# First layer of a four-layer graph network: who keeps the transposed adjacency, who compares the edges, and when the degrees' powers are taken

**Profiler page.** The page is one execution under the profiler, slowest core; times in us unless marked ns, Lnnn a source line. Parts: engine busy times, 40 slices in busy tenths (PEclk is TensorE's granted clock), DMA queues, the critical chain, the costliest instruction groups (busy, mean ns, idle before and its releaser), DMA issues.

```text
span 997.8 us, 18638 instructions
## 1 busy us (share of the span) xinstructions
PE 904.1 (91%) x5433; PEld 768.0 (77%) x5433; DVE 749.1 (75%) x2717; ACT 782.5 (78%) x1581; POOL 654.1 (66%) x560
## 2 busy tenths in 40 slices
PE   4777689999999999999999878499999999999997
PEld 3667568888888888888888677377777788777896
DVE  4798866666666666666689999488888788888885
ACT  3799787777777777777766579499989898898996
POOL 2477535655555656565666657388878888888896
PEclk9999999999999999999999979799999999999999
DMA  7240000000000000000000022000000100000000
GB/s 201 69 131 25 1 1 1 1 1 1 1 1 1 2 1 1 1 1 1 1 1 22 22 68 82 14 14 25 26 26 25 46 26 25 25 25 26 26 25 22
DMA packets 48139, 25.36 MB, mean 25 GB/s; under 512 B 2852, under 2 KB 47607, under 8 KB 48039
## 3 DMA queue, kind: packets, MB, share of 16 engines
q1 hardware_dynamic: 46768, 23.44, 8.3%
q10 hardware_dynamic: 1078, 0.53, 0.2%
q0 software_dynamic: 192, 0.20, 0.1%
HBM read 18.92 MB, written 4.19 MB: 23 GB/s over the span
## 4 chain that ended last, share of the span: by engine, by line
PE 46%; POOL 24%; ACT 10%; DVE 9%; issue 9%; SPq 1%; DMA 1%; POOLq 0%; DVEq 0%; ACTq 0%
POOL edges L396 11%; PE ps L1047 11%; PE ps L1049 11%; PE ps L1048 11%; POOL gT_all L389 6%; PE ps L1100 6%; POOL edges L389 5%; ACT work L733 3%; PE ps L1079 3%; DVE bn L426 2%; ACT hT_all L860 1%; ACT work L779 1%; POOL work L403 1%; DMA hT_all<-in_L_gnn_fc_w 1%; PE ps L1169 1%
## 5 line engine op out<-in xcount | busy, mean ns | idle before, releaser
L371 POOL TENSOR_TENSOR work<-hT_all,work 128x512 f32<-128x512 f32 x80 | 120.6, 1508 | 181.4 <-ACT work L825 181.4
L1047 PE MATMUL ps<-split,gru_w 128*128 128x512 f32 x480 | 197.4, 411 | 1.4 <-DVE split L574 1.4
L1049 PE MATMUL ps<-split,gru_w 128*128 128x512 f32 x480 | 190.1, 396 | 0.0
L1048 PE MATMUL ps<-split,gru_w 128*128 128x512 f32 x480 | 190.0, 396 | 0.0
L1169 PE MATMUL ps<-hT_all,edges 128*128 128x128 f32 x1024 | 141.1, 281 | 11.4 <-ACT edges L895 11.3
L1169 PEld LDWEIGHTS ps<-hT_all,edges 128*128 128x128 f32 x1024 | 125.4, 191 | 22.7 <-ACT edges L895 20.2
L396 POOL TENSOR_TENSOR edges<-edges,small 128x512 f32<-128x512 f32 x128 | 134.4, 1050 | 10.8 <-DVE small L654 10.8
L375 POOL TENSOR_TENSOR work<-work 128x512 f32<-128x512 f32 x80 | 129.1, 1614 | 6.3
L597 DVE SCALAR_TENSOR_TENSOR work<-ps,gate_b,work 128x512 f32<-128x512 f32 x80 | 60.0, 751 | 78.7 <-ACT work L817 78.5
L349 POOL TENSOR_TENSOR rstd<-ve,half 128x4 f32<-128x4 f32 x64 | 66.4, 1038 | 78.7 <-DVE ve L436 59.9
L649 DVE TENSOR_REDUCE small<-edges 128x4 f32<-128x512 f32 x128 | 86.8, 678 | 41.3 <-ACT edges L889 41.0
(11 more groups left out here) (166 smaller groups left out, 2275.5 us busy)
## 6 DMA issues: line engine op xcount, KB each, us to landing
gT_all<-in_adj SPq DMA_DIRECT2D x32, 256.0 KB, 2.9
x_all<-in_x SPq DMA_DIRECT2D x16, 256.0 KB, 3.3
work<-in_adj SPq DMA_DIRECT2D x16, 256.0 KB, 2.8
out_x<-x_all SPq DMA_DIRECT2D x16, 256.0 KB, 2.6
gru_w<-split SPq DMA_DIRECT2D x64, 4.0 KB
gru_w<-gru_w SPq DMA_DIRECT2D x64, 4.0 KB
hT_all<-in_L_gnn_fp_w ACTq DMA_DIRECT2D x1, 512.0 KB, 8.2
hT_all<-in_L_gnn_fc_w SPq DMA_DIRECT2D x1, 512.0 KB, 8.3
```

Of the source, the lines that this page charges most:

```text
L371: pool.tensor_tensor(flat(diff[:, b]), hT_all[:, g], flat(cand_n[:, b]), ALU.subtract).then_inc(c_d, 1)
L1047: pe.matmul(ps[:, bank], hi, split[:, b, src], start=start, stop=False)
L1048: pe.matmul(ps[:, bank], lo, split[:, b, src], start=False, stop=False)
L1049: return pe.matmul(ps[:, bank], hi, split[:, b, src + 1], start=False, stop=stop)
```

**Starting point.**

| what | value |
|---|---|
| time, median of 3 (lowest, highest) | 999.74 us (999.17, 1000.22) |
| profiled execution, its time and its span | 999.65 us, 997.8 us |
| busy over the span | PE 91%, DVE 75%, ACT 78%, POOL 66% |
| busy in 50 to 75 us, of 25 us | PE 18.0, DVE 22.7, ACT 24.8, POOL 19.8 |
| busy in 75 to 100 us, of 25 us | PE 19.3, DVE 21.9, ACT 23.8, POOL 19.4 |
| busy in 300 to 400 us, of 100 us | PE 100.0, DVE 64.7, ACT 74.0, POOL 56.4 |
| GpSimd's power of 128 x 4, mean over 64 | 1.04 us |
| GpSimd's tensor_scalar of 128 x 512 (layer 3's mask), median | 0.62 us |

**Computes.**

```python
h = relu(layernorm(x)); x = x + attention0(h, adj)   # layer 0
h = relu(layernorm(x)); x = x + gated(h, adj)        # layer 1, 5 recurrent steps
h = relu(layernorm(x)); x = x + gcn(h, adj)          # layer 2
h = relu(layernorm(x)); x = x + attention3(h, adj)   # layer 3, 8 heads

# layer 0: h = hidden @ W_w.T + W_b
e, f = h @ a1, h @ a2
u = mask * exp(e[:, :, None] + f[:, None, :] + a_b)  # mask is adj
h_prime = (u / sum(u, axis=2)) @ h
# layer 1 needs the edges
A = (adj != 0)
for l in range(5):
    agg = einsum('bij,bid->bjd', A, h @ weight[l])
    h = gru_cell(agg, h)
# layer 2 needs the degrees' powers
d = sum(adj + eye, axis=-1) ** -0.5
```

**Modification.** The comparison of the edges moves from VectorE to GpSimd, written with two is_equal in a row. The copy of the transposed adjacency out of PSUM stays on ScalarE for even groups and goes to VectorE, as the first stage of its turn, for odd ones; the semaphore `a_adjT` is now one for each of the two engines. The degrees' powers leave the first layer and are done by GpSimd in the second recurrent step.

```diff
@@ -153,7 +153,8 @@
 
         x_ld = [sem(f"x_landed{i}") for i in range(2)]
         a_ld = [sem(f"adj_landed{i}") for i in range(4)]
-        a_T, a_Ta, a_adjT, a_hT = sem("a_h_transposed"), sem("a_adj_transposed"), sem("a_adjT_kept"), sem("a_hT_kept")
+        a_T, a_Ta, a_hT = sem("a_h_transposed"), sem("a_adj_transposed"), sem("a_hT_kept")
+        a_adjT = [sem("a_adjT_kept_by_scalar"), sem("a_adjT_kept_by_vector")]
         a_proj, a_exp, a_Y, a_agg = sem("a_projected"), sem("a_exps"), sem("a_Y"), sem("a_aggregated")
         a_edges, a_xb, a_s1, a_s2, a_s3 = sem("a_edges"), sem("a_xb"), sem("a_den"), sem("a_rden"), sem("a_scale")
         a_x1 = sem("a_x1")
@@ -252,6 +253,9 @@
 
         def max_of(u):
             return X_buf[u % 4][:, ROWS:ROWS + GW]
+
+        def by_graph(ap):
+            return ap.rearrange("p (j e) -> p j e", e=P)
 
         def flat(ap):
             return ap.rearrange("p j e -> p (j e)")
@@ -356,12 +360,21 @@
                 back(pool, a_x1, g - 1)
                 pool.tensor_tensor(xb_s[:, b], x_all[:, g], bcast(b0row[:, :]), ALU.add).then_inc(a_xb, 1)
 
+            def take_edges(g, q, _):
+
+                pool.wait_ge(a_ld[q], (g - q) * 4 + 16)
+                pool.tensor_scalar(edges[:, g], adj4[:, q], 0.0, 0.0, ALU.is_equal, ALU.is_equal).then_inc(a_edges, 1)
+
             def deg_pow(g, b, _):
 
                 pool.wait_ge(a_s3, g * 2 + 1)
                 pool.tensor_tensor(deg[:, g], deg[:, g], half[:, :], ALU.pow).then_inc(d_pow, 1)
 
-            sweep((1, [(-1, x_plus_b), (4, ln_pow(A_PH)), (-3, deg_pow)]), (1, [(4, ln_pow(B_PH))]))
+            sweep((1, [(-1, by_pairs(x_plus_b)), (4, by_pairs(ln_pow(A_PH))), (0, take_edges)]), (1, [(4, by_pairs(ln_pow(B_PH)))]), ring=4)
+
+            def deg_pow_in_second_step(g, b, l):
+                if l == 1:
+                    deg_pow(g, b, l)
 
             def h_minus_n(g, b, l):
 
@@ -380,7 +393,7 @@
                 t = hT_all[:, g].rearrange("p (j e) -> p j e", e=P)
                 pool.tensor_tensor(t, t, bcast(b2row[:, :]), ALU.add).then_inc(d_t1, 1)
 
-            sweep((STEPS, [(0, h_minus_n)]), (1, [(-4, add_b2), (2, ln_pow(D_PH))]), (3 / NG, [(2, ln_pow(E_PH))]))
+            sweep((STEPS, [(0, h_minus_n), (0, deg_pow_in_second_step)]), (1, [(-4, add_b2), (2, ln_pow(D_PH))]), (3 / NG, [(2, ln_pow(E_PH))]))
             pool.wait_ge(d_HT, NG)
 
             def shift(u):
@@ -529,10 +542,13 @@
                 last.then_inc(a_ycol, 1)
 
 
-            def take_edges(g, q, _):
-
-                dve.wait_ge(a_ld[q], (g - q) * 4 + 16)
-                dve.tensor_scalar(edges[:, g], adj4[:, q], 0.0, None, ALU.not_equal).then_inc(a_edges, 1)
+            def keep_adjT(g, q, _):
+
+                if g % 2 == 0:
+                    return
+                dve.wait_ge(a_Ta, g + 1)
+                back(dve, a_agg, g - 1)
+                dve.tensor_copy(adjT_s[:, g % 2], by_graph(ps[:, 1])).then_inc(a_adjT[1], 1)
 
             def finish(g, b, _):
 
@@ -560,8 +576,8 @@
                 dve.wait_ge(b_g, g + 1)
                 dve.tensor_copy(gT_all[:, g], ps[:, 1]).then_inc(b_gT, 1)
 
-            sweep((1, [(2, prepare), (4, by_pairs(ln_stats(A_PH, lambda g, b: dve.wait_ge(x_ld[b], (g - b) * 8 + 16)))),
-                            (-2, by_pairs(finish)), (3, by_pairs(ln_shift(A_PH))), (0, take_edges), (2, prepare_more)]),
+            sweep((1, [(2, prepare), (0, keep_adjT), (4, by_pairs(ln_stats(A_PH, lambda g, b: dve.wait_ge(x_ld[b], (g - b) * 8 + 16)))),
+                            (-2, by_pairs(finish)), (3, by_pairs(ln_shift(A_PH))), (2, prepare_more)]),
                   (1, [(4, by_pairs(ln_stats(B_PH, lambda g, b: dve.wait_ge(a_x1, g + 1)))),
                        (3, by_pairs(ln_shift(B_PH))), (1, keep_gT)]), ring=4)
 
@@ -761,9 +777,11 @@
 
             def keep_adjT(g, b, _):
 
+                if b:
+                    return
                 act.wait_ge(a_Ta, g + 1)
                 back(act, a_agg, g - 1)
-                act.activation(adjT_s[:, b], ps[:, 1].rearrange("p (j e) -> p j e", e=P), ACT.Copy).then_inc(a_adjT, 1)
+                act.activation(adjT_s[:, b], by_graph(ps[:, 1]), ACT.Copy).then_inc(a_adjT[0], 1)
 
             def exps(g, b, _):
 
@@ -1002,7 +1020,7 @@
             def adj_transposes(g, q, _):
 
                 pe.wait_ge(a_ld[q], (g - q) * 4 + 16)
-                back(pe, a_adjT, g)
+                back(pe, a_adjT[(g - 1) % 2], (g + 1) // 2)
                 for j in range(GW):
                     last = pe.transpose(ps[:, 1, j * P:(j + 1) * P], adj4[:, q, j], ident[:, :])
                 last.then_inc(a_Ta, 1)
@@ -1019,7 +1037,7 @@
             def aggregate(g, b, _):
 
                 pe.wait_ge(a_Y, g + 1)
-                pe.wait_ge(a_adjT, g + 1)
+                pe.wait_ge(a_adjT[b], g // 2 + 1)
                 back(pe, a_x1, g)
                 for j in range(GW):
                     o = (j % 2) * 256
@@ -1030,7 +1048,8 @@
 
                 pe.wait_ge(a_edges, g + 1)
                 if isinstance(g, int) and g == 0:
-                    pe.wait_ge(a_adjT, NG)
+                    for kept in a_adjT:
+                        pe.wait_ge(kept, NG // 2)
                 back(pe, b_gT, g)
                 for j in range(GW):
                     last = pe.matmul(ps[:, 1, j * P:(j + 1) * P], h_s[:, b, j], edges[:, g, j], start=True, stop=True)
```

**Outcome.** Change in run time: +1.3%.

The changed kernel takes 1012.51 us (1011.20 to 1015.18) against 999.36 us for the kernel before on the same chip: ratio 1.0131, 95% interval 1.0116 to 1.0146, slower by about 13 us. The two profiled executions have spans of 1010.7 and 997.8 us, 12.9 us apart.

The account below looks back on a forecast made before the run. ScalarE and VectorE were taken as full in the first layer's steady stretch, 3.98 us a group. Waits plus 7 us, given back minus 2.5 us: plus 4.5, shaded to plus 4.3, so 1004.0 us, range 999.0 to 1007.0.

Parts of the forecast that it names:

- Which copies wait: First layer: VectorE's copies for groups 3, 5, 7, 9 and 11 wait; from group 13 the next layer's statistics hide it.
- The cost of a pair: First layer: odd group's statistics 1.7 us later, even group's 0.3 us earlier; a pair loses 1.4 us, in all plus 7 us.
- What would be given back: Shorter ScalarE and TensorE chain parts, comparisons outweighing copies, GpSimd's powers no longer beside VectorE's small operations: minus 2.5 us.
- The powers: Degrees' powers cost nothing in the recurrent step, where GpSimd idles 2.27 us before each subtraction and TensorE is always busy.
- The way to the other side: VectorE's wait overlaps existing waits; ScalarE's relief, 0.25 us per group over about twelve groups, gives 996.8 us; faster 0.18.

**Why the prediction was right in its direction and short by a factor of three.**

The main cause of the measured 13 us is a wait that the change itself makes. VectorE's copy of the transposed adjacency overwrites a buffer that the aggregation two groups back still reads. That aggregation can only start when VectorE's own finish (division and residual) of the group before has freed the PSUM banks. VectorE, in order, therefore stands 1.3 to 1.7 us before the copy of each odd group: 7.2 us before five copies between 40 and 86 us. With a third buffer for the kept transpose, so that the copy waits for nothing recent, and nothing else changed, the kernel took 1004.4 us instead of 1012.5; with all copies back on ScalarE it took 1003.0 us.

**Which copies wait.** The forecast said that the copies of groups 3, 5, 7, 9 and 11 wait and that later ones are hidden by the next layer's statistics. That held: VectorE was busy or nearly so ahead of the copies of groups 13 and 15 (gaps of none and 0.41 us).

**The cost of a pair.** The forecast had a pair of groups lose 1.4 us, five pairs 7 us. Measured: 9.81 - 7.97 = 1.84 us a pair, and 9.6 us from the start of group 0's finish to that of group 9's. The wait and the copy (0.69 us) had the forecast sizes: the five turns with a copy lasted 6.5, 5.9 and three times 5.5 us against 3.98 before, so in the steady ones 1.5 us were lost where 1.7 were forecast. The steady miss is in the turn without a copy. It should have gained 0.3 us and lost 0.3: 4.30 us. There VectorE's small operation on the variance, 0.17 us in the turn with the copy and 0.31 us in the kernel before, takes 0.96 us. In one such turn it starts at 61.26 us and ends at 62.22, just when GpSimd's addition that began at 60.92 ends (62.20). The Trainium skill, SBUF — State Buffer, section "Who interferes with whom", says that VectorE in its two-port modes and GpSimd take a shared pair of ports for a whole instruction and the second one is blocked until the first is done. This trace agrees in that row; in which mode the operation ran, no run shows. With the comparison given back to VectorE and the wait kept, this small operation took 0.17 us each time between 45 and 90 us, but the pair still took 9.82 us: VectorE paid the two comparisons itself, and TensorE's granted clock between 50 and 75 us was 0.86 where it was 1.00 in the changed kernel.

**What would be given back.** This is the step that failed most: "I estimate minus 2.5 us". The profiled executions show plus 3.3 us: 3.9 us more between the start of group 9's finish and the end, less a lead of 0.6 us that the changed kernel had when group 0's finish started. With the pairs' 9.6 us this makes the 12.9 us between the two spans. The first half of the estimate was that shorter ScalarE and TensorE parts of the chain, and four comparisons saved against two copies on VectorE, shorten the layer's last part. From group 9's finish to the first recurrent product the changed kernel took 61.5 us, where it was 58.5 before. The second half was that GpSimd's powers would no longer fall beside VectorE's small operations. In that last part the kernel before had one small multiplication on VectorE drawn out from 0.16 to 1.08 us beside GpSimd's addition, and with the powers alone moved there was still one, of 1.09 us: nothing was given back. The changed kernel had three, of 1.20, 1.11 and 1.12 us, each beside GpSimd's 1.27 us addition (the first from 96.57 to 97.77, the addition from 96.48 to 97.75).

What made the last part longer is bounded by the other kernels, one profiled execution of each. With the comparison back on VectorE it still took 61.5 us, and with the third buffer in place of the wait 61.6 us (with both 60.1 us); with all copies back on ScalarE, GpSimd still comparing, it took 56.8 us. As far as one execution of each can tell, these 3 us go with VectorE's copies, and neither GpSimd's comparison nor the wait accounts for them. Nor does the clock: between 75 and 115 us TensorE's granted clock was 0.91 before and 0.85 after the change, but also 0.91 with the comparison back, where the stretch was as long. By which path the copies cost it stays open.

**GpSimd's own pace.** The forecast did not price the comparison on GpSimd at all. Its turn is 1.27 + 1.04 + 1.94 = 4.25 us, more than the 3.98 us that the group took before. Behind the larger wait this is nearly hidden: with the comparison given back to VectorE and the wait kept the kernel was 11.4 us above the kernel before beside it, against 13.2 us, and the ranges overlap. With the copies on ScalarE it is the bound: groups 4.30 us apart and 1003.0 us, against 999.1 us with the powers alone moved. So neither way of removing the wait made this change a gain.

**The powers.** Forecast to cost nothing in the recurrent step. With them alone moved the kernel took 999.1 us against 1000.2, ratio 0.9987 (0.9974 to 0.9999), and TensorE was busy all the time from 150 to 560 us. This step held.

**The way to the other side.** That VectorE's wait would overlap waits it already had, and the kernel end at 996.8 us (twelve groups at 0.25 us from 999.7 make 996.7), did not occur. Even with the wait removed by the third buffer and the comparison back on VectorE, the kernel took 1002.1 us: a pair then takes 8.28 us, since VectorE has both copy and comparison and was nearly full before the change (22.7 of 25 us). The forecast's own numbers could have warned of it: a comparison of 0.42 us less and half a copy of 0.68 us more frees VectorE only 0.08 us a group, not 0.25.

What also stays open is why the order of VectorE's turn helps so little. With the copy moved behind the statistics, and GpSimd still comparing, VectorE's idle time before the copies fell from 7.2 to 0.2 us, but the kernel still took 1009.6 us, only 3 to 4 us less, against 1004.4 us with the third buffer. Its trace shows TensorE held 3.1 us behind the copy, small VectorE operations drawn out, and a stretch at lower clock; these were not taken apart.

**What to carry to other kernels.**

Before a piece of work moves to another in-order engine, follow its semaphore wait back one step further: if the event it needs is released by that same engine's last act, the engine will stand for the round trip, however idle it looked. Add a buffer, so that it waits for nothing recent: the third one here was worth 8 to 9 us. Putting other work in front of it was worth 3 to 4 us here. The sign of such a wait was that the busy shares of TensorE, VectorE and ScalarE between 50 and 75 us fell together while the time rose.

**What the runs showed that was not expected.**

- A comparison of 128 x 512 on GpSimd, one input and two is_equal, took 1.93 us, with 1.92 to 1.94 over all sixteen. The same form with an addition and a multiplication (the fourth layer's mask) has a median of 0.62 us in the kernel before, and VectorE's comparison 0.42 us. The Trainium skill, GPSIMD Engine Reference, section "Engine selection", calls one-input elementwise work on GpSimd roughly line-rate; for this pair of operations the 1.93 us beside VectorE's 0.42 say otherwise, and the measurement decides.
- TensorE's clock was lower where its neighbours' waits left it standing, but not each time. Between 75 and 125 us the granted clock averaged 0.86 and 0.80 after the change, against 0.93 and 0.93 before. From the timeline of the changed kernel:

```profile
69.78 1.13 PE L1044 MATMUL ps<-work 128*128 128x130 f32 x8 [2.37 <-DVE x_all L570]
...
79.59 2.07 PE L1044 MATMUL ps<-work 128*128 128x130 f32 x8 [2.37 <-DVE x_all L570]
...
89.39 1.99 PE L1044 MATMUL ps<-work 128*128 128x130 f32 x8 [1.88 <-DVE x_all L570]
...
91.42 0.16 DVE L558 COPY small<-ps 128x4 f32<-128x4 f32 x1 [2.10 <-PE ps L1044]
...
113.74 2.07 PE L1044 MATMUL ps<-work 128*128 128x130 f32 x8 [1.73 <-DVE x_all L570]
```

  The aggregation takes 1.13 us at full clock and about 2 us in three of these rows, after TensorE had stood 2.4, 1.9 and 1.7 us. At 89.39 VectorE's next finish waits for it, 2.1 us. But at 69.78 TensorE had stood the same 2.37 us as at 79.59, and the aggregation took 1.13 us. So the stand just before does not by itself tell the clock. The Trainium skill, TensorE: Matmul & The Clock Gate, section "What's actually happening", names two levels, 1.2 and 2.4 GHz, of which an idle engine gets the lower; aggregations nearly twice as long agree with the two levels.
- The third layer, whose code is the same in both kernels, is where the last of the 12.9 us goes, about 1 us: the last recurrent products load their weights 11.8 us late (577.2 against 565.4) and the first attention products of the fourth layer 13.0 us late (671.7 against 658.7). The granted clock in the second and third 10 us of it was 0.62 and 0.72, against 0.69 and 0.83 before. That the clock is the cause was not tested.
